# Two deformable-convolution blocks on one core: convolutions of other tiles moved between TensorE's turn and its sums, next products last

### What does this kernel compute?

```python
x = mixture(x); x = mixture(x)                      # x + ffn(mean over pixels)
for norm in (batch_norm, group_norm):               # the two blocks
    out = relu(norm(conv1x1(x, w1)))                # 256 -> 64 channels
    om = conv3x3(out, w_off) + b_off                # 9 row offsets, 9 column offsets, 9 masks
    sampled = bilinear_sample(out, py(om), px(om)) * sigmoid(om[:, 18:27])
    out = einsum('bckhw,ock->bohw', sampled, w2)    # 9 taps
    out = relu(norm(out))
    x = relu(norm(conv1x1(out, w3)) + x)            # 64 -> 256 channels
```

### Which lines change?

TensorE's list in step n becomes: turn(n+1), small statistics matmuls, convolutions of other tiles, sums(n), products(n+1). In step 0 of a visit of the second block, the mean of the tile (`mean2`) stands ahead of the turn, and TensorE waits for its copy behind the turn. VectorE and ScalarE take the results of a convolution in the step in which it runs, where several took them in the step after. A third buffer of the centred tile `zc` takes the place of two waits.

```diff
@@ TensorE (products, then the loop over steps)
-        pe.wait_ge(om_ready, min(len(VISITS), 2 + (n - 2 + 3) // QUADS))
+        pe.wait_ge(om_ready, min(len(VISITS), 2 + (n + 2) // QUADS))
     else:
-        free67(n - 1)
+        free67(n)
...
+                if q == 0 and u1 is not None:
+                    pe.wait_ge(s_ready, n + 1)
+                    mean2(u1)
                 if n + 1 < STEPS:
                     turn(n + 1)
                 else:
                     pe.wait_ge(s_ready, n + 1)
+                if q == 0 and u1 is not None:
+                    pe.wait_ge(LB.g_mu, u1 + 1)
                 if q == 3 and v + 2 < len(VISITS):
                     om_turn(v + 2)
-                if q == 0 and u1 is not None:
-                    mean2(u1)
...
                 if n + 1 < STEPS:
                     turn_ninth(n + 1)
-                    products(n + 1)
-                sums(n)
-                if a1 is not None and q != 2 or u1 is not None and q >= 2 or q == 1:
-                    pe.wait_ge(g_ready, min(2 * n + 4, 2 * STEPS))
+                pe.wait_ge(g_ready, 2 * n + 2)
                 if q < 2 and a1 is not None:
                     conv3(LA, a1, q)
                 if q == 3 and a1 is not None:
                     conv1(a1)
                 if q >= 2 and u1 is not None:
-                    if n + 1 == STEPS:
-                        mean2(TILES - 1)
-                        pe.wait_ge(LB.z_c, 2 * u1 + 1)
                     conv3(LB, u1, q - 2)
                 if q == 1 and v + 2 < len(VISITS):
                     off_conv(v + 2)
+                sums(n)
+                if n + 1 < STEPS:
+                    products(n + 1)
+            mean2(l7)
@@ ScalarE
                 if q == 0 and a1 is not None:
                     norm2(a1, n)
-                if q == 0 and a2 is not None:
-                    c1_copy(a2, n)
-                if q == 2 and v + 2 < len(VISITS):
-                    om_evac(v + 2)
+                if q == 0 and u1 is not None:
+                    mu2(u1)
                 if n + 1 < STEPS:
                     act.wait_ge(t_done, n + 2)
-                if q == 0 and u1 is not None:
-                    mu2(u1)
...
                 if n + 1 < STEPS:
                     evac_s(n + 1)
+                if q == 1 and v + 2 < len(VISITS):
+                    om_evac(v + 2)
+                if q == 3 and a1 is not None:
+                    c1_copy(a1, n)
+                if q == 2 and a1 is not None:
+                    relu_x(LA, a1, 1)
+                if n + 1 < STEPS:
                     evac_g(n + 1, 0)
                     evac_g(n + 1, 1)
...
-                    if u2 is not None:
-                        square3(u2, 1)        # q == 0; now square3(u1, 1) in q == 3
...
-                        square3(u1, 0)        # q == 3; now in q == 2
@@ VectorE
                 if q == 0:
-                    if u2 is not None:
-                        centre3(u2, 1)        # now centre3(u1, 1) in q == 3, after weights
...
+                    if a1 is not None:
+                        residual(a1, 0)       # after weights; was in q == 1, ahead of them
                 if q == 1:
+                    weights(n + 2)
                     if a1 is not None:
-                        residual(a1, 0)
-                    weights(n + 2)
+                        residual(a1, 1)       # was in q == 2
                 if q == 2:
-                    if a1 is not None:
-                        residual(a1, 1)
                     weights(n + 2)
+                    if u1 is not None:
+                        centre3(u1, 0)        # was in q == 3, ahead of weights
@@ centre3
-                if t == TILES - 1:
-                    dv.wait_ge(pool_added, m + 1)
-                elif t >= 2:
-                    dv.wait_ge(LB.r_ready, 2 * t + m - 3)
+                if t >= 3:
+                    dv.wait_ge(LB.r_ready, 2 * t + m - 5)
```

More of the change, by code:

```diff
@@ L181, in build_program @@
         rest = arena[:, 4 * n_hat:]
[L182 to L187, removed]
+        zc = rest[:, 0:12 * N].rearrange("p (t m n) -> p t m n", t=3, m=2)
+        zsq = rest[:, 12 * N:16 * N].rearrange("p (m n) -> p m n", m=2)
+        om_sb = rest[:, 16 * N:17 * N].rearrange("p (r h n) -> p r h n", r=2, h=2)
+        om_t = rest[:, 17 * N:18 * N].rearrange("p (r h q c) -> p r h q c", r=2, h=2, q=QUADS)
+        xc1 = rest[:, 18 * N:19 * N]
+        ed = rest[:, 19 * N:19 * N + 4 * HAT].rearrange("p (r e n) -> p r e n", r=2, e=2)
         h_t = s_src[:, :, :, :].rearrange("p a j n -> p (a j n)")[:, 0:2 * HID].rearrange(
@@ L353, in pool_add @@
                 v = xpair(t, m)
-                po.tensor_tensor(v, v, zc[:, t % 2, m, :].rearrange("p (h n) -> p h n", h=2), ALU.add).then_inc(pool_added, 1)
+                po.tensor_tensor(v, v, zc[:, t % 3, m, :].rearrange("p (h n) -> p h n", h=2), ALU.add).then_inc(pool_added, 1)
             l5, l6 = TILES - 3, TILES - 2
@@ L360, in _ @@
             po.wait_ge(LB.z_scale, l6)
-            v = zc[:, l5 % 2, 1, :].rearrange("p (b n) -> p b n", n=PIX)
+            v = zc[:, l5 % 3, 1, :].rearrange("p (b n) -> p b n", n=PIX)
             po.tensor_tensor(v, v, spread(small[:, R_Z + 5, 16:32], 2, [P, 16, PIX]), ALU.mult).then_inc(scaled5, 1)
@@ L574, in square3 @@
                     act.wait_ge(LB.z_sum, 2 * t + m - 1)
-                act.activation(zsq[:, m], zc[:, t % 2, m, :], ACT.Square).then_inc(LB.z_sq, 1)
+                act.activation(zsq[:, m], zc[:, t % 3, m, :], ACT.Square).then_inc(LB.z_sq, 1)
             def variance3(t, b=2):
@@ L652, in _ @@
                 if q == 2:
-                    if a1 is not None:
-                        relu_x(LA, a1, 1)
+                    if u1 is not None:
+                        square3(u1, 0)
                     if u3 is not None:
@@ L660, in _ @@
                     if u1 is not None:
-                        square3(u1, 0)
+                        square3(u1, 1)
                     if u3 is not None:
@@ L666, in _ @@
             square2(l7)
-            square3(l6, 1)
             variance2(l7)
@@ L1247, in centre3 @@
                 dv.wait_ge(LB.zm_ready, t + 1)
-                if t == TILES - 1:
-                    dv.wait_ge(pool_added, m + 1)
-                elif t >= 2:
-                    dv.wait_ge(LB.r_ready, 2 * t + m - 3)
-                dv.tensor_tensor(img(zc[:, t % 2, m, :]), pair(b).rearrange("p c (b n) -> p (c b) n", n=PIX),
+                if t >= 3:
+                    dv.wait_ge(LB.r_ready, 2 * t + m - 5)
+                dv.tensor_tensor(img(zc[:, t % 3, m, :]), pair(b).rearrange("p c (b n) -> p (c b) n", n=PIX),
                                  spread(small[:, R_ZM, 16 * m:16 * m + 16], 2, [P, 16, PIX]), ALU.subtract).then_inc(LB.z_c, 1)
@@ L1262, in scale3 @@
                 dv.wait_ge(LB.z_scale, t + 1)
-                v = img(zc[:, t % 2, m, :])
+                v = img(zc[:, t % 3, m, :])
                 dv.tensor_tensor(v, v, spread(small[:, row, 16 * m:16 * m + 16], 2, [P, 16, PIX]),
@@ L1269, in add_x @@
                 v = xpair(t, m)
-                dv.scalar_tensor_tensor(v, zc[:, t % 2, m, :].rearrange("p (h n) -> p h n", h=2), p256[:, m, 5:6], v,
+                dv.scalar_tensor_tensor(v, zc[:, t % 3, m, :].rearrange("p (h n) -> p h n", h=2), p256[:, m, 5:6], v,
                                         ALU.add, ALU.add).then_inc(LB.r_ready, 1)
@@ L1320, in _ @@
                 if q == 2:
-                    if a1 is not None:
-                        residual(a1, 1)
                     weights(n + 2)
+                    if u1 is not None:
+                        centre3(u1, 0)
                     if a2 is not None:
@@ L1330, in _ @@
                 if q == 3:
+                    weights(n + 2)
                     if u1 is not None:
-                        centre3(u1, 0)
-                    weights(n + 2)
+                        centre3(u1, 1)
                     if a2 is not None:
@@ L1347, in _ @@
             centre2(l7)
-            centre3(l6, 1)
             square_sum2(l7)
@@ L1373, in _ @@
                 v = xpair(l7, 1)[:, h]
-                dv.scalar_tensor_tensor(v, zc[:, l7 % 2, 1, h * N:(h + 1) * N], p256[:, 1, 5:6], v,
+                dv.scalar_tensor_tensor(v, zc[:, l7 % 3, 1, h * N:(h + 1) * N], p256[:, 1, 5:6], v,
                                         ALU.add, ALU.add).then_inc(last_added, 1)
```

### What does the profiler show before the change?

The page is one execution under the profiler, slowest core; times in us unless marked ns, Lnnn a source line. Parts: engine busy times, 40 slices in busy tenths (PEclk is TensorE's granted clock), DMA queues, the critical chain, the costliest instruction groups (busy, mean ns, idle before and its releaser), DMA issues. The chain is left out here.

```text
span 553.8 us, 18163 instructions
## 1 busy us (share of the span) xinstructions
PE 495.5 (89%) x7838; PEld 368.3 (67%) x7838; DVE 346.2 (63%) x544; ACT 348.6 (63%) x642; POOL 34.1 (6%) x51
## 2 busy tenths in 40 slices
PE   3899999999998999999999999999899998989860
PEld 1369998999975776666766756666576565656540
DVE  5830002500019667766767677657879999899887
ACT  1243333333347878887877887776858878687653
POOL 0000000000000000000000000000010330102533
PEclk9989999999999999999999999999999999999995
DMA  8899997177000000000000000000000211112224
GB/s 340 328 371 371 421 392 300 59 301 297 0 3 2 4 3 2 2 4 1 4 2 3 3 2 2 2 3 4 2 4 3 77 41 40 41 39 79 76 78 152
DMA packets 13433, 53.41 MB, mean 96 GB/s; under 512 B 2216, under 2 KB 2600, under 8 KB 9264
## 3 DMA queue, kind: packets, MB, share of 16 engines
q1 hardware_dynamic: 13216, 52.19, 24.3%
q10 hardware_dynamic: 144, 0.13, 0.1%
HBM read 43.93 MB, written 8.39 MB: 94 GB/s over the span
## 5 line engine op out<-in xcount | busy, mean ns | idle before, releaser
L899 PEld LDWEIGHTS psum<-s_src,g_sb 128*64 128x64 f32 x2560 | 79.8, 138 | 31.7 <-issue 22.9
L1171 DVE TENSOR_TENSOR st<-arena 128x576 f32<-128x576 f32 x128 | 90.8, 750 | 0.8
L899 PE MATMUL psum<-s_src,g_sb 128*64 128x64 f32 x2560 | 88.7, 224 | 0.0
L876 PE MATMUL psum<-c2w,out 64*64 64x320 f32 x1024 | 84.5, 442 | 0.8 <-DVE arena L1252 0.8
L495 ACT ACTIVATE g_sb<-psum 128x640 f32<-128x640 f32 x128 | 83.3, 709 | 0.6 <-PE psum L876 0.5
L410 ACT ACTIVATE s_src<-psum,b 128x128 f32<-128x128 f32 x128 | 36.5, 368 | 68.0 <-PE psum L773 68.0
L487 ACT ACTIVATE s_src<-psum 128x1152 f32<-128x1152 f32 x64 | 72.0, 1125 | 11.0 <-PE psum L855 11.0
L850 PEld LDWEIGHTS psum<-cst,st 128*128 128x128 f32 x512 | 54.9, 141 | 28.6 <-issue 20.8
L850 PE MATMUL psum<-cst,st 128*128 128x128 f32 x512 | 70.1, 280 | 2.7 <-ACT s_src L487 1.3
L1094 DVE SCALAR_TENSOR_TENSOR st<-psum,st 128x256 f32<-128x256 f32 x16 | 7.7, 484 | 90.2 <-PE psum L784 89.7
L773 PEld LDWEIGHTS psum<-st,arena 128*128 128x128 f32 x512 | 59.5, 192 | 0.9 <-issue 0.2
(11 more groups left out here) (144 smaller groups left out, 596.1 us busy)
## 6 DMA issues: line engine op xcount, KB each, us to landing
arena<-in_w SPq DMA_DIRECT2D x32, 1024.0 KB, 10.0
x<-in_x SPq DMA_DIRECT2D x16, 512.0 KB, 9.8
out_y<-x SPq DMA_DIRECT2D x15, 512.0 KB, 3.1
c2w<-in_c2w SPq DMA_DIRECT2D x1, 640.0 KB, 15.3
out_y<-x SPq DMA_DIRECT2D x2, 256.0 KB, 2.6
cst<-in_consts SPq DMA_DIRECT2D x1, 440.5 KB, 15.9
offw<-in_offw SPq DMA_DIRECT2D x2, 144.0 KB, 14.6
c3w<-in_c3w SPq DMA_DIRECT2D x2, 128.0 KB, 14.5
```

Source lines behind the costliest of these rows:

```text
L876: ins = mm(bank[(3, 6)[i] + h][tap * CB:(tap + 1) * CB, 0:GW], out1[r, c:c + PIX], c2w[r, l, tap, :], start=True, stop=True)
L899: ins = mm(bank[5][h * CB:(h + 1) * CB, c:c + PIX], g_sb[:, n % 2, i, h, j * CB:(j + 1) * CB], s_src[:, n % 2, chunk, i * PIX:(i + 1) * PI ...
L1171: dv.tensor_tensor(st[:, 2 * (n % 2) + h, :].rearrange("p (k a b) -> p k a b", k=TAPS, a=IMG_H), spread(hats[:, w % 4, h, q, 1], 3, full), ...
```

### How long did it take before?

| what | us |
|---|---|
| median of three runs | 558.15 |
| profiled execution, its own time | 555.89 |
| its span in the trace | 553.8 |
| TensorE matmul busy over the span | 495.5 (89%) |
| VectorE, ScalarE busy over the span | 346.2 (63%), 348.6 (63%) |
| TensorE busy in 200 to 230 / 290 to 320 / 440 to 470 / 470 to 500 us | 29.58 / 29.32 / 27.24 / 25.89 of 30 |
| VectorE busy in the same stretches | 21.29 / 21.96 / 28.36 / 27.05 |
| ScalarE busy in the same stretches | 23.94 / 23.65 / 25.69 / 22.69 |
| one step on TensorE: eight transposes, ninth, products, (512-column) conv3, offset convolution | 1.09, 0.31, 1.31, 1.13, 2.06 |
| ScalarE: copy of the turned weights, ReLU of the sums, square of the centred tile | 1.13, 0.80, 0.65 |
| VectorE: reduction of a 128x512 tile, weights of a step | 0.68, 1.42 |
| TensorE's wait for the reduction of squares, at 441.8 us | 0.45 |

### What was predicted before the run?

TensorE was taken as the bound in the steady steps, idle only a few per cent. Terms -12 + 14 + 5 + 10 + 5 + 5 - 2 gave +25 us, 583 us, 80% range 564 to 602.

### What happened to the run time?

Change in run time: +9.9%.

The changed kernel takes 615.19 us (median of four, 614.74 to 615.78) against 558.9 us of the kernel before, run beside it (median of four), a ratio of 1.099 (95% interval 1.095 to 1.103). The prediction had the side right and the size wrong: 583 us, with 602 us as its upper bound.

What follows compares the result with a forecast made beforehand.

Steps and rivals of the forecast that it cites:

- the waits for ScalarE's copies ahead of convolutions go away, -12 us: Steady steps: convolutions follow the turn and need only copies of the step before, so waits of 11.7 us vanish: -12.
- TensorE would wait at the head of step 0 for a reduction: Second block, tile's mean ahead of the turn: VectorE's reduction queues late, about 2.5 us of stall in six tiles, +14.
- the small matmuls for the variance and for the third norm's mean would wait: Second block, seven tiles: variance waits for copy end, square, reduction, +5; third norm's mean for copy end, ReLU, reduction, +10.
- the first block's convolution would wait for the ReLU of the sums, +5: First block: this ReLU (0.80 us) comes after the copies and must precede the convolution, +0.7 in eight tiles, +5.
- ScalarE's copy of the turned weights would come late, +5: After the short third step: ScalarE, about 80% busy, idles between its two kinds of copies; late s_src likely, +5.
- the end would be shorter, -2: End of the kernel: it loses one centring and a wait for GpSimd, -2 us.
- It removes no work: Whole change: it takes away TensorE's waits for copies ahead of convolutions, but no work.

### Why the prediction had the side right and the size wrong

The main cause of the 56 us is the order of ScalarE's and VectorE's lists against TensorE's, with the waits and the lower TensorE clock that came of it. The change makes the products TensorE's last work of a step; ScalarE copies them 1.3 us long while TensorE already turns the next weights, and whatever ScalarE has queued behind the copies, or VectorE behind late work, reaches TensorE's small statistics matmuls too late. With three of ScalarE's items (the square of the centred tile, the ReLU of the second norm and the hat function) moved from behind these copies to ahead of them, and nothing else touched, the time fell from 615.2 to 579.3 us; with the reduction, copy and centring of a tile's mean moved forward too, to 566.2 us. That is 49 of the 56 us, with the products still last on TensorE. The change gains nothing even so: 566.2 us is 1% above the kernel before (interval 0.5 to 1.5%).

Two other accounts fall short. Moving the mean's matmul back behind the turn alone left the time at 616.7 us. VectorE's new list put into the kernel before took 626.8 us, but there VectorE waits 96 us for results of the last convolution, against 25 in the changed kernel, so that loss is not the changed kernel's.

The Trainium skill, in "TensorE: Matmul & The Clock Gate", section "Architectural detail: the array is 16× 32×32, not 1× 128×128", calls the queues of ScalarE and VectorE strictly first in, first out. The trace agrees: a square whose input was ready at 472.39 us starts at 477.25 us, behind the copies, though ScalarE had stood idle for 1.98 us ahead of them.

Step by step:

- That the waits for ScalarE's copies ahead of convolutions go away, -12 us, was right: 11.7 us became 1.4.
- That TensorE would wait at the head of step 0 for a reduction which VectorE has queued behind a scaling and the distances, +14 us, was right: 12.6 us in seven waits, 0.9 before.
- That the small matmuls for the variance and for the third norm's mean would wait for items behind the copies, +5 and +10, was right: 4.0 to 10.8 us (9.0 of them in the steps, the rest in the end) and 1.1 to 10.4 us.
- That the first block's convolution would wait for the ReLU of the sums, +5, was right: 5.3 us in eight waits of 0.7.
- That ScalarE's copy of the turned weights would come late, +5, was wrong: that wait is 1.3 us, as before. The turn waited for VectorE's weights instead, 8.4 us (0.4 before): the hat function stood behind the copies, the masks behind it, and the weights behind the masks. With the three items ahead of the copies, the hat function among them, VectorE's wait for the hat function fell from 51.6 to 15.3 us, and the turn's wait was gone.
- That the end would be shorter, -2, did not come: from the last sums on it is 33.1 us, 32.3 before.
- The step that failed is the sum: it has no term for TensorE's own matmul time. It added waits, and from "It removes no work" it took the work to last as long as before. The waits alone came near: about +27 in the steps were forecast, and TensorE's idle time there grew by 32.9 us. But the same matmuls (6469 and 6474 records) took 352.4 us where they took 327.3, at a granted clock of 0.95 instead of 1.00. These 25.1 us were not in the forecast at all, nor in its upper bound. By an estimate from these figures the clock is most of them: a mean of 0.95 over 409.5 us leaves out about 20 us of full clock, which the matmuls can have lost at most. The rest has other causes, such as short waits inside a record: the products at 512.40 us took 1.94 us at a granted clock of 1.00, with a gap of 0.50 us in their weight loads.

How the clock falls shows behind the mean in the changed kernel's timeline (start, length, instruction, idle time before it):

```profile
496.62 0.77 PE L876 MATMUL psum<-c2w,out 64*64 64x320 f32 x8 [0.87 <-ACT g_sb L495]
499.69 0.56 PE L925 MATMUL psum<-small,cst 128*128 128x8 f32 x2 [2.30 <-DVE small L1218]
500.10 1.95 PE L850 MATMUL psum<-cst,st 128*128 128x128 f32 x8
501.84 0.42 PE L855 MATMUL psum<-cst,st 128*128 128x128 f32 x1
502.19 2.40 PE L899 MATMUL psum<-s_src,g_sb 128*64 128x64 f32 x40
...
506.48 1.09 PE L850 MATMUL psum<-cst,st 128*128 128x128 f32 x8
```

After idling 0.87 us within the products and 2.30 us behind them, TensorE takes 1.95 us for eight transposes and 2.40 us for the sums. Later in the same visit the transposes take 1.09 us again, and sums at full clock take 1.39: for some 6 us the engine ran at the lower of its two levels, 1.2 instead of 2.4 GHz. The granted clock is 0.50 from 500 to 506 us. The Trainium skill, in "TensorE: Matmul & The Clock Gate", section "What's actually happening", has these two levels, the lower one after idling; the trace agrees, with 0.50 here and 1.00 in the same place once the wait was filled. Eight matmuls that nothing reads, put into this wait, brought the clock there from a mean of 0.59 over 7.81 us to 1.00 and the time from 615.2 to 608.8 us without shortening any chain. So 6.4 us are shown as the price of the drops behind this wait. Most of the 25.1 us went when the waits went (335.0 us of busy time in the steps with the three items moved, 332.0 with the mean's chain moved too); what the other drops cost was not tried alone.

### What carries over to other kernels?

On engines that run their lists in order, moving one engine's work later within a step moves everything the others have queued behind its results; when the order of one list changes, walk each chain that comes back to it and put its items where the other engine would otherwise wait for the late result. Here ScalarE stood idle ahead of its copies of the products, 92.6 us in 60 waits of up to 2.9 us (changed kernel, 170 to 590 us), at times with ready work behind them:

```profile
ACT g_sb L495 <- PE psum L876: 92.6, 60, 2.9
```

And where a forecast adds waits of about 2 us on TensorE, give it a term for the matmuls behind them at the lower clock: here it could be some 20 of the 58 us.

### What was not expected of the hardware?

A wait of about 2 us lowered TensorE's clock in some visits and not in others. Two visits of the changed kernel (start, length, instruction, idle time before it):

```profile
413.55 0.36 PE L925 MATMUL psum<-small,cst 128*128 128x8 f32 x2 [2.01 <-DVE small L1218]
413.77 1.86 PE L850 MATMUL psum<-cst,st 128*128 128x128 f32 x8
```

```profile
442.48 0.36 PE L925 MATMUL psum<-small,cst 128*128 128x8 f32 x2 [1.93 <-DVE small L1218]
442.76 1.06 PE L850 MATMUL psum<-cst,st 128*128 128x128 f32 x8
```

Behind 2.01 us of idling the eight transposes took 1.86 us (granted clock 0.62 from 413.55 to 418.00 us), behind 1.93 us they took 1.06 (1.00 from 442.48 to 446.40 us). What decides between the two is not shown here.

A single wait of 2 us is not needed either. With the mean's matmul moved back behind the turn no single wait of one such step was over 1.2 us (1.18 us ahead of the mean, 1.04 ahead of the sums, and 0.88 within the products before), and yet the next products took 2.41 us instead of 1.31, at a granted clock of 0.50 (timeline of that run):

```profile
477.57 2.41 PE L876 MATMUL psum<-c2w,out 64*64 64x320 f32 x16
```

So splitting the wait did not save the clock in this step; over all steps of that run (170.00 to 579.98 us) the granted clock was 0.97, against 0.95 in the changed kernel, without any gain in time.
